# Seven of a kernel's 19 narrow experts computed in three joint units, with their tokens as the stationary operand

**Profile.** The page is one execution under the profiler, slowest core; times in us unless marked ns, Lnnn a source line. Parts: engine busy times, 40 slices in busy tenths (PEclk is TensorE's granted clock), DMA queues, the critical chain, the costliest instruction groups (busy, mean ns, idle before and its releaser), DMA issues.

```text
span 539.2 us, 11373 instructions
## 1 busy us (share of the span) xinstructions
PE 486.7 (90%) x3913; PEld 420.6 (78%) x3914; DVE 217.3 (40%) x727; ACT 230.6 (43%) x554; POOL 140.1 (26%) x260
## 2 busy tenths in 40 slices
PE   1998986999999989789999999999999999999930
PEld 1987984777788767676667899888899999999920
DVE  3534632687788788721111111121222222222217
ACT  2744633566666755112222233333444444444414
POOL 0000100257667757730022222121221111111110
PEclk9999997799999999969999999999999999999975
DMA  8833793001000000169555557668589989998528
GB/s 237 270 117 111 243 381 136 0 2 33 23 24 31 29 15 32 39 179 278 147 157 155 153 164 214 201 180 253 172 278 253 302 246 297 253 283 259 135 92 279
DMA packets 66474, 89.64 MB, mean 166 GB/s; under 512 B 21750, under 2 KB 35936, under 8 KB 66422
## 3 DMA queue, kind: packets, MB, share of 16 engines
q1 hardware_dynamic: 61652, 80.23, 49.9%
q0 software_dynamic: 3792, 7.42, 4.0%
q10 hardware_dynamic: 978, 1.33, 0.9%
HBM read 70.41 MB, written 18.55 MB: 165 GB/s over the span
## 4 chain that ended last, share of the span: by engine, by line
PE 78%; DMA 10%; issue 4%; DVE 3%; POOL 3%; ACT 1%; ACTq 0%; POOLq 0%; SPq 0%; DVEq 0%
PE PS L1170 28%; PE PS L1160 14%; DMA slots<-pad 5%; PE PS L786 5%; PE PS L832 4%; PE PS L1179 4%; PE PS L1189 3%; PE PS L961 3%; PE PS L789 2%; PE PS L1149 2%; PE PS L820 2%; PE PS L977 2%; PE PS L897 2%; PE PS L930 2%; PE PS L916 1%
## 5 line engine op out<-in xcount | busy, mean ns | idle before, releaser
L1170 PE MATMUL PS<-arena,W 128*128 128x128 f32 (+12 forms) x1024 | 163.6, 308 | 0.0
L1170 PEld LDWEIGHTS PS<-arena,W 128*128 128x128 f32 x1024 | 140.1, 191 | 17.3 <-issue 9.6
L769 ACT ACTIVATE arena<-PS,b12s 128x128 f32<-128x128 f32 (+12 forms) x128 | 50.9, 397 | 149.3 <-PE PS L1170 149.3
L582 POOL DMA_INDIRECT results<-arena x48 | 45.8, 954 | 239.8 <-DVE arena L1651 128.5
L1160 PE MATMUL PS<-arena,W 96*128 96x128 f32 (+12 forms) x512 | 78.0, 305 | 0.0
L1160 PEld LDWEIGHTS PS<-arena,W 96*128 96x128 f32 x512 | 69.9, 192 | 4.8 <-issue 0.4
L764 ACT ACTIVATE arena<-PS,b12s 128x128 f32<-128x128 f32 (+12 forms) x128 | 50.8, 397 | 27.5 <-PE PS L1160 20.3
L1642 DVE COPY arena<-PS 64x128 f32<-64x128 f32 (+12 forms) x32 | 10.6, 331 | 112.6 <-PE PS L1179 112.6
L832 PE MATMUL PS<-tokwT,arena 128*128 128x192 f32 x256 | 44.3, 327 | 0.9 <-issue 0.5
L832 PEld LDWEIGHTS PS<-tokwT,arena 128*128 128x128 f32 x256 | 41.2, 190 | 1.4 <-issue 0.8
L1651 DVE COPY arena<-PS 128x192 f32<-128x192 f32 (+1 forms) x32 | 14.0, 439 | 67.1 <-PE PS L1189 67.1
(11 more groups left out here) (258 smaller groups left out, 695.3 us busy)
## 6 DMA issues: line engine op xcount, KB each, us to landing
W<-in_L_ffn_W_dram SPq DMA_DIRECT2D x32, 1024.0 KB, 7.3
W<-in_L_ffn_W_dram SPq DMA_DIRECT2D x32, 384.0 KB, 4.1
slots<-pad SPq DMA_DIRECT2D x1, 9312.0 KB, 29.6
arena<-in_x_dram SPq DMA_DIRECT2D x16, 512.0 KB, 4.7
W<-in_L_ffn_W_dram SPq DMA_DIRECT2D x32, 128.0 KB
W<-results SPq DMA_DIRECT2D x3, 768.0 KB, 6.1
arena<-slots SPq DMA_DIRECT2D x10, 194.0 KB, 2.5
arena<-slots SPq DMA_DIRECT2D x19, 97.0 KB, 5.0
```

What stands on the lines that cost most here:

```text
L582: pool.indirect_dma_start(out=results, out_offset=bass.IndirectOffsetOnAxis(ap=xs[k % 4][0:rows, c, D:D + 1].bitcast(u32), axis=0), in_=yb ...
L769: act.activation(h2b[:, m, 0:W], PS[:, L2_BANKS[m], 0:W], ACT.Gelu, bias=b12s[:, 4 + m, k:k + 1]).then_inc(sem("g2"), 1)
L1170: ins = pe.matmul(PS[:, L2_BANKS[m], 0:W], W2[slot][:, q, m * P:(m + 1) * P], h1b[:, q, 0:W], start=(q == 0), stop=(q == 3))
```

**Old kernel.**

- median of 3 runs: 542.26 us (540.98 to 546.45)
- the profiled execution: 542.17 us, span 539.2 us
- TensorE matmul busy: 486.7 us (90%)
- VectorE, ScalarE, GpSimd busy: 217.3, 230.6, 140.1 us
- mean granted TensorE clock: 0.957 of full
- HBM read, written: 70.41 MB, 18.55 MB
- chain that ended last: TensorE 78%, DMA 10%

**Computes.**

```python
def _L0_ffn_ref(x, gate_w, W1, b1, W2, b2, W3, b3, Wl, bl):
    scores = jax.nn.softmax(xt @ gate_w.T, axis=-1)
    topk_w, topk_idx = jax.lax.top_k(scores, TOPK)          # E, TOPK = 32, 2
    topk_w = topk_w / (topk_w.sum(-1, keepdims=True) + 1e-20)
    gelu = lambda v: jax.nn.gelu(v, approximate=False)
    h = gelu(jnp.einsum('nd,edh->enh', xt, W1) + b1[:, None, :])
    h = gelu(jnp.einsum('enh,ehg->eng', h, W2) + b2[:, None, :])
    z = jnp.einsum('eng,egb->enb', h, W3) + b3[:, None, :]
    out_all = jnp.einsum('enb,ebo->eno', z, Wl) + bl[:, None, :]
    sel = jnp.take_along_axis(out_all.transpose(1, 0, 2), topk_idx[:, :, None], axis=1)
    y = (sel * topk_w[:, :, None]).sum(axis=1)
```

**Patch.** The widths of positions 25 to 28 become 64 and of 29 to 31 become 32. These seven no longer have a turn of their own: 29, 30, 31 form one unit that is woven into single positions 13 and 14, 25 and 26 one in 16 and 17, 27 and 28 one in 19 and 20. In a unit each expert owns a stretch of 32 or 64 PSUM partitions; in layers one and two its tokens are stationary and 512 columns of its weights move. VectorE adds the bias, which is loaded as broadcast rows, ScalarE applies Gelu, and TensorE transposes the result for the next layer. A fifth weight slot lies over buffers of the earlier stages. GpSimd's wait for the padding moves from the start of the pipeline to its first scatter. Not shown are semaphores that are merged or renumbered, and `TURN[k]` in the place of `k` for slots and counts of the single positions.

```diff
...
-WIDTHS = (344, 328, 304, 256, 216, 216, 192, 184, 176, 168, 160, 144, 136) + (P,) * 19
...
-RING = 4
+RING = 5
+SPARE_SLOT = 3
+SINGLES = 25
+JOINT = (((29, 0, 32), (30, 32, 32), (31, 64, 32)), ((25, 0, 64), (26, 64, 64)), ((27, 0, 64), (28, 64, 64)))
+JOINT_AT = (13, 16, 19)
+UNITS = []
+for _k in range(SINGLES):
+    UNITS.append((_k,))
+    if _k in JOINT_AT:
+        UNITS.append(tuple(m[0] for m in JOINT[JOINT_AT.index(_k)]))
+ORDER = [k for u in UNITS for k in u]
+TURN = {k: i for i, k in enumerate(ORDER)}
+UNIT = {k: i for i, u in enumerate(UNITS) for k in u}
+JOINED = [m[0] for g in JOINT for m in g]
+LINKS = 15
...
+        early = sb("early", [P, 3840])
+        tokwT = early[:, 0:GROUPS * D].rearrange("p (g n) -> p g n", g=GROUPS)
...
-        wa = sb("wa", [HALF + 1, 2, 3 * D])
-        was = sb("was", [HALF + 1, 2, 3 * D])
+        wa = early[0:HALF + 1, 1536:1536 + 6 * D].rearrange("p (c n) -> p c n", c=2)
+        was = early[0:HALF + 1, 1536 + 6 * D:1536 + 12 * D].rearrange("p (c n) -> p c n", c=2)
...
+        W1 = [sb(f"W1_{i}", [HALF, 2, HID]) for i in range(RING - 1)]
+        W1.append(early[0:HALF, 0:2 * HID].rearrange("p (c n) -> p c n", c=2))
+        W2 = [sb(f"W2_{i}", [P, 4, HID]) for i in range(RING - 1)]
+        W2.append(early[:, 2 * HID:6 * HID].rearrange("p (c n) -> p c n", c=4))
...
+        blocks = [W2[SPARE_SLOT][:, 2 * i:2 * i + 2, :].rearrange("p a (j n) -> p (a j) n", j=4) for i in range(2)]
...
+        W3.append(early[:, 6 * HID:6 * HID + 4 * BOT].rearrange("p (c n) -> p c n", c=4))
...
+        WL.append(early[:, 6 * HID + 4 * BOT:6 * HID + 4 * BOT + D])
+        b1p, b2p = probs[0][:, 0:HID], probs[1][:, 0:HID]
+        hj = pT[0][:, 0:4, :].rearrange("p c n -> p (c n)")
+        hjT = pT[1][:, 0:4, :]
+        xjT = qT[0]
+        zj = xT[0][:, 0, :]
+        xj = row[0]
...
-            def load_rest(slot, e, w2_in, w3_in):
+            def load_rest(slot, e, w2_in):
                 one = bass.ds(e, 1)
                 sp.dma_start(W2[slot][:, :, :], w2[one].rearrange("a (c p) n -> p (a c) n", p=P)).then_inc(w2_in, 16)
-                sp.dma_start(W3[slot][:, :, :], w3[one].rearrange("a (c p) n -> p (a c) n", p=P)).then_inc(w3_in, 16)
-                sp.dma_start(WL[slot][0:BOT, :], wl[one].rearrange("a p n -> (a p) n")).then_inc(w3_in, 16)
-                sp.dma_start(WL[slot][BOT:BOT + 1, :], bl[one, :]).then_inc(w3_in, 16)
-            def load_expert(k):
+                sp.dma_start(W3[slot][:, :, :], w3[one].rearrange("a (c p) n -> p (a c) n", p=P)).then_inc(w2_in, 16)
+                sp.dma_start(WL[slot][0:BOT, :], wl[one].rearrange("a p n -> (a p) n")).then_inc(w2_in, 16)
+                sp.dma_start(WL[slot][BOT:BOT + 1, :], bl[one, :]).then_inc(w2_in, 16)
+            def load_joined(k, e, base):
+                one = bass.ds(e, 1)
+                g, m = [(g, m) for g in range(len(JOINT)) for m in range(len(JOINT[g])) if JOINT[g][m][0] == k][0]
+                pos, at, rows = JOINT[g][m]
+                need(sp, "joint_sent", 16 * sum(len(JOINT[i]) for i in range(g)))
+                sp.dma_start(xj[m][0:rows, :], slots[bass.ds(base, rows), :]).then_inc(sem("joint_in"), 16)
+                sp.dma_start(b1p[at:at + rows, :], b1[one, :].broadcast_to([rows, HID])).then_inc(sem("joint_in"), 16)
+                sp.dma_start(b2p[at:at + rows, :], b2[one, :].broadcast_to([rows, HID])).then_inc(sem("joint_in"), 16)
+            def load_expert(i):
+                k = ORDER[i]
                 e = sp.value_load(expert_i[0:1, k:k + 1], min_val=0, max_val=EXPERTS - 1)
                 base = sp.value_load(base_i[0:1, k:k + 1], min_val=0, max_val=(EXPERTS - 1) * CAP)
-                slot, n = k % RING, len(parts(k))
-                if k >= RING:
-                    sp.wait_ge(sem("l4"), k - RING + 1)
+                slot, chunks = i % RING, len(parts(k))
+                if i >= RING:
+                    sp.wait_ge(sem("l4"), i - RING + 1)
                 load_first(slot, e, sem(f"w1_in{slot}"))
-                if k == 0:
-                    for i in range(NT - 4, NT):
-                        scattered(sp, i, i)
+                if i == 0:
+                    for n in range(NT - 4, NT):
+                        scattered(sp, n, n)
+                if i >= 4:
+                    load_rest(slot, e, sem(f"w2_in{slot}"))
+                if k >= SINGLES:
+                    load_joined(k, e, base)
+                    return
                 if k >= 4:
-                    load_rest(slot, e, sem(f"w2_in{slot}"), sem(f"w3_in{slot}"))
                     sp.wait_ge(sem(f"sent{k % 4}"), sent(k - 4))
-                sp.dma_start(xs[k % 4][:, 0:n, :], slots[bass.ds(base, n * P), :].rearrange("(c p) d -> p c d", p=P)).then_inc(sem(f"xs_in{k % 4}"), 16)
-                if k < 4:
-                    load_rest(slot, e, sem(f"w2_in{slot}"), sem(f"w3_in{slot}"))
+                sp.dma_start(xs[k % 4][:, 0:chunks, :], slots[bass.ds(base, chunks * P), :].rearrange("(c p) d -> p c d", p=P)).then_inc(sem(f"xs_in{k % 4}"), 16)
+                if i < 4:
+                    load_rest(slot, e, sem(f"w2_in{slot}"))
             sp.wait_ge(sem("table"), 2)
-            for k in range(RING - 1):
-                load_expert(k)
+            for i in range(SPARE_SLOT):
+                load_expert(i)
...
                 if "G" in stages:
+                    if isinstance(k, int) and k == 6:
+                        pool.wait_ge(sem("filled"), 16)
                     pool.wait_ge(sem("slot"), f + 1)
...
-            pool.wait_ge(sem("filled"), 16)
             pipeline(pool, step)
...
+            for u, members in enumerate(UNITS):
+                pool.wait_ge(sem("y_out"), u + 1)
+                if u:
+                    all_gone(u - 1)
+                if len(members) == 1:
+                    k = members[0]
+                    for c, rows in parts(k):
+                        send(yb[u % 3][0:rows, c, :], xs[k % 4][0:rows, c, D:D + 1], sem(f"sent{k % 4}"))
+                else:
+                    for m, k in enumerate(members):
+                        if m:
+                            pool.wait_ge(sem("joint_sent"), joint_sent(members[m - 1]))
+                        rows = WIDTHS[k]
+                        send(yb[u % 3][0:rows, m, :], xj[m][0:rows, D:D + 1], sem("joint_sent"))
...
-            for k in range(EXPERTS):
+            def joint_gelu(g, n):
+                act.wait_ge(sem("joint"), link(g, n - 1))
+                rows = joint_rows(g)
+                act.activation(hj[0:rows, :], hj[0:rows, :], ACT.Gelu).then_inc(sem("joint"), 1)
+            for k in range(SINGLES):
                 W = WIDTHS[k]
+                g = joint_at(k)
...
                     act.activation(h1b[:, m, 0:W], PS[:, L1_BANKS[m], 0:W], ACT.Gelu, bias=b12s[:, m, k:k + 1]).then_inc(sem("g1"), 1)
...
                     act.activation(h2b[:, m, 0:W], PS[:, L2_BANKS[m], 0:W], ACT.Gelu, bias=b12s[:, 4 + m, k:k + 1]).then_inc(sem("g2"), 1)
...
+                    if m == 1 and g is not None:
+                        joint_gelu(g, 5)
+                if g is not None:
+                    joint_gelu(g, 10)
...
+            def joint_turn_rows(g, k):
+                pe.wait_ge(sem("g1"), 4 * k + 2)
+                pe.wait_ge(sem("joint_in"), joint_in(g))
+                for m, (pos, at, rows) in enumerate(JOINT[g]):
+                    for q in range(2):
+                        ins = pe.transpose(PS[0:HALF, 2, q * P + at:q * P + at + rows], xj[m][0:rows, q * HALF:(q + 1) * HALF],
+                                           ident[0:rows, 0:rows])
+                ins.then_inc(sem("joint"), 1)
+            def joint_layer1(g):
+                for pos, at, rows in JOINT[g]:
+                    i = TURN[pos]
+                    pe.wait_ge(sem(f"w1_in{i % RING}"), 16 * (i // RING) + 16)
+                pe.wait_ge(sem("joint"), link(g, 2))
+                for q in range(2):
+                    for pos, at, rows in JOINT[g]:
+                        ins = pe.matmul(PS[at:at + rows, 1, :], xjT[:, q, at:at + rows], W1[TURN[pos] % RING][:, q, :],
+                                        start=(q == 0), stop=(q == 1), skip_group_check=True)
+                ins.then_inc(sem("joint"), 1)
+            def joint_turn(g, bank, n):
+                pe.wait_ge(sem("joint"), link(g, n - 1))
+                rows = joint_rows(g)
+                for c in range(4):
+                    ins = pe.transpose(PS[:, bank, c * P:c * P + rows], hj[0:rows, c * P:(c + 1) * P], ident[0:rows, 0:rows])
+                ins.then_inc(sem("joint"), 1)
+            def joint_layer2(g, k):
+                for pos, at, rows in JOINT[g]:
+                    i = TURN[pos]
+                    pe.wait_ge(sem(f"w2_in{i % RING}"), 64 * (i // RING) + 64)
+                pe.wait_ge(sem("g2"), 4 * k + 1)
+                pe.wait_ge(sem("joint"), link(g, 7))
+                for q in range(4):
```

(173 more changed lines are left out.)

67 lines of the change are left out of this document (34 added, 33 removed).

**Effect.** The edit cost 9.3% of the run time.

The changed kernel takes 595.17 us (median of 5 runs, 587.45 to 596.03) against 542.26 before (5 runs): a ratio of 1.0925, 95% interval 1.0872 to 1.0979. The forecast was 530. The profiled execution took 587.45 us with a span of 585.6 us, 46.4 longer than the span before, and the mean granted clock fell from 0.957 to 0.913.

The account below looks back on a forecast made before the run. The prediction took always-busy TensorE to set the expert stage's end. From 542.26 us, -46.8 (experts out) + 27 (units) + 7.5 (unit waits) + 5 (DMA waits) - 5 (padding) = -12.3 gave about 530 us, range 519 to 540.

Parts of the forecast that it names:

- Seven narrow experts out, 46.8 us; three units in, 27 us: Expert stage, TensorE: removing seven narrow experts of 6.69 us saves 46.8; three units with overlapping column stretches add 27 us.
- 2.5 us of waits inside each unit, from one link of its chain to the next: Inside units: PSUM emptying, activation, transposing and copying, only partly covered by layer two, add 2.5 us each, 7.5 in all.
- 5 us of waits for DMA: Narrow expert turns: units want two or three weight sets in about one turn; five slots smooth that partly, adding 5 us.
- 5 us back from the padding: Before the expert stage: lifting GpSimd's 22.2 us padding wait, behind which TensorE stood still and ran half-clock, returns about 5 us.
- The way to slower that was named: Units' layers one and two: column stretches don't overlap, costing 39 us, not 18; time near 553 us; slower by over 1%: 0.05.

**Why the prediction was wrong.**

**The main cause.** The change made the kernel 53 us slower because the inputs of the joined experts, and of the singles next to them, come too late. TensorE stood still for 55.65 us in the narrow positions, where it had not waited before: 39.6 us for token rows and biases of the three units (experts 29 to 31 as a triple, 25 and 26, 27 and 28 as pairs) and 16.1 us for token rows of singles, the experts that kept a turn of their own. With the joined experts taken out of the supply (weights not loaded, no weight slots, no shared row buffers), and the same arithmetic instructions, the kernel took 524.8 us with 5.5 us idle, 17.6 less than the kernel before beside it. So the arithmetic saves what was hoped, and the supply loses 70 us.

**What the supply consists of.** Three causes are shown by taking them away. Weight slots: a triple and its two neighbours fill all five, so the next expert is loaded only when layer four frees a slot in the very position that wants its rows; with own row buffers for every unit and single, a sixth slot took the time from 574.8 to 561.2 us; with the joined weights not loaded besides, leaving the joined experts out of the slots took it from 550.9 to 524.8. Bytes: two or three sets of 1.58 MB in one turn; not loading the joined weights took the time from 595.2 to 569.6 us. Waits in the one in-order program that issues all loads: row buffers shared by the units hold everything behind them until the last unit's results have landed in DRAM; own buffers for each unit took the time from 595.2 to 582.9 us. Own pieces of the row buffers for each narrow single on top of that gave 574.8, but the 95% intervals of these two overlap and the idle time did not fall (39.5 and 40.7 us), so they are not shown to be a cause. The time that SyncE needs to issue the loads has a part too: 5 us of waiting were left behind the triple's 24 DMAs when slots, bytes and scattered results were out of the way. The steps overlap, so their sizes don't add up to one split.

**Seven narrow experts out, 46.8 us; three units in, 27 us.** Right. A pair costs 9.5 us where nothing is late; if the triple does too, which no run shows undisturbed, that is 28.5 for three. A pair's eight 512-column matmuls of layer two took 3.58 us and the triple's twelve 3.57, where one after another at about 0.94 they would take 7.5 and 11.3: two stretches of columns overlap twofold and three threefold. The Trainium skill, TensorEngine Tiling (Array Packing), section Key Properties, says that different tiles of the array can load weights and multiply in parallel; the trace agrees.

**2.5 us of waits inside each unit, from one link of its chain to the next.** Wrong, too high. The chain of bias addition, activation and transposes was hidden: the only idle rows that it leaves are of 0.15 us (and one of 0.34 us behind the triple, where the singles' rows are in time), and in the changed kernel the addition at this size took 0.69 us where 1.1 had been read from a copy.

**5 us of waits for DMA.** This is the step that failed: it was 55.65 us. The step had the right fact, that a unit wants two or three sets of weights in about one turn, and then guessed the price from the DMA engines' busy share (92% at 265 GB/s). The busy share was no guide: in 440 to 460 us, with TensorE idle two thirds of the time, it was 0.68, and inside the stall ahead of the third unit it was 0.10 between 492 and 496 us, when SyncE had waited for scattered results until 494.1, and 1.11 between 502 and 504, once the loads were issued. What had to be counted was the distance between the issue of a load and its use. Before, the load of expert k could be issued once layer four of k-4 was done, which is inside k-3, two turns before its rows are wanted. With a triple between k-1 and k, five slots put that moment inside k-1, where the rows are wanted; from then it took 2.8 us until the load of the rows was reached in the issue order, and 5.4 more until they had landed.

**The clock.** Missing from the sum. Less idle time, TensorE took 125.65 us from position 13 to the end. At the full clock 111.9 would be expected: twelve singles of 6.69, 28.5 for the units, and the 3.1 that the last expert's last two layers took before too (130.2 less nineteen of 6.69). The other 14 us are work at half clock behind the stalls: TensorE was busy for 28 us of this stage at a granted clock of 0.50. Eight halves of 128-column matmuls took 1.05 us ahead of the second unit's stall and 2.07 behind it. The levels are two, full and half. The Trainium skill, TensorE: Matmul & The Clock Gate, Part 1, says that the clock gate knows only these two, 2.4 and 1.2 GHz; the two durations agree.

**5 us back from the padding.** Right. The first layer of the first expert starts at 237.8 us and no longer at 242.6, the clock between 90 and 100 us is 1.00 and no longer 0.50, and with this part alone the kernel took 538.4 us against 543.0.

**The way to slower that was named** was columns that don't overlap, with a time near 553 us, and anything slower by over 1% had a chance of 0.05. The columns do overlap; the kernel became slower in another way, by inputs that are late, and by far more.

So -5 for the padding, -18 for the units, +56 idle and +14 at half clock make +47, beside 46.4 for the difference of the two spans. (The medians differ by 53, as the profiled execution is the quickest of its five.)

**What to carry to other kernels.**

When compute in a stage gets shorter, recount the supply before believing the gain: for each load, from which event it may be issued, how many turns ahead of its use that is in buffers and not in microseconds, and what else stands ahead of it in the same issuing program. A step that takes several buffers of a ring at once shortens the distance of its neighbours too, and a wait in the loader for one consumer (here: results landed, since the row ids are read from the input buffer) holds up loads that have nothing to do with it. Stalls cost more than their length where the clock falls with them: a quarter more here (14 us beside 56).

**What the runs showed of the hardware that was not expected.**

SyncE needs 5.7 us to issue one joined expert's eight DMAs and read its two registers (in the changed kernel the weights of the second and third expert of the triple were issued at 381.65 and 387.40 us), nearly the 6.7 us of a whole narrow turn. Three of them in a row are 16 us in which nothing else is issued, and with the weights cut to one row each the interval was still 5 us: in the main it is the issuing and not the bytes.

The scatters to DRAM, 128 rows or fewer, took 2.1 us from issue to landing where the DMA engines had little else to do (at 444.19 us, with a share of 0.11) and 6 to 8 us where weights were being loaded, and here they are made one after another.
